# A token-routed kernel: the last block in four parts, the gated experts' weights kept on chip

### What is the reference?

```python
E, H = 8, 341                       # experts, hidden width; every token goes to TOP_K = 2 of them
w1, w3: [8, 341, 128]; w2: [8, 128, 341]
y(expert) = (silu(x @ w1.T) * (x @ w3.T)) @ w2.T
out = sum over the token's two experts of weight * y(expert)
```

### What does the change do?

Layers F and H now take the tokens in four parts of 16 tiles instead of two of 32. The eight spare tiles come once a part, so each of the two layers has 4 x (32 + 8) = 160 expert tiles instead of 144. The matrices w1 and w3 of all eight experts of F are loaded once and stay in SBUF; the loads per tile go. The first two products of an F tile now have tokens on partitions and 341 columns, one matmul each in place of three; three transposes and a ScalarE copy then put the hidden numbers on partitions for the third product. The bank that routing and graph convolution use in turn is guarded by a small new class. The planner's ranks follow the four parts. Layer B keeps its two halves.

```diff
-HALVES = ((0, 32), (32, 32))
-
-
-def half_tiles(h, top_k=2):
-
-    return top_k * HALVES[h][1] + SPARE
+PARTS = {1: ((0, 32), (32, 32)), 2: ((0, 16), (16, 16), (32, 16), (48, 16))}
+
+
+def part_tiles(h, top_k=2):
+
+    return top_k * PARTS[top_k][h][1] + SPARE
 
 
 def first_tile(h, top_k=2):
 
-    return sum(half_tiles(i, top_k) for i in range(h))
+    return sum(part_tiles(i, top_k) for i in range(h))
...
-    per_tile = m.act != "gelu"
+    per_tile = m.act == "relu"
     w_up = None if per_tile else sc.sb("w_up", [P, E, H])
+    w_gate = sc.sb("w_gate", [P, E, H]) if m.gated else None
     w_down = sc.sb("w_down", [P, E, C, D])
     b_down = None if m.gated else sc.sb("b_down", [P, E, D])
...
         loads.append((w_up[:, e, :], g_in[m.src + "_up"][e].rearrange("e d f -> d e f")))
+        if m.gated:
+            loads.append((w_gate[:, e, :], g_in[m.src + "_up3"][e].rearrange("e d f -> d e f")))
     for c, (f0, nf) in enumerate(m.chunks):
...
-    W_SLOTS = 4
-
-    def __init__(self, nc, sc, *args, ring, wt, weights_of, banks, room_free):
+    def __init__(self, nc, sc, *args, ring, banks, room_free):
         super().__init__(nc, sc, *args, ring, room_free=room_free)
-        self.wt, self.weights_of = wt, weights_of
-        self.w_in = sc.sems("F_w_in", self.W_SLOTS)
-        self.h_ready = sc.sem("F_h_ready")
+        self.h_ready, self.act_ready, self.h_turned = sc.sem("F_h_ready"), sc.sem("F_act_ready"), sc.sem("F_h_turned")
         self.cleared, self.gate_done = sc.sem("F_cleared"), sc.sem("F_gate_done")
-        self.pUp, self.pGate, self.pX, self.pY = banks[0], banks[1], banks[3], (banks[4], banks[2])
-        n = len(self.m.chunks)
-        self.xT, self.hT = [b[:, 0, :] for b in ring.xT], [b[:, 0:n, :] for b in ring.hT]
-        self.h = [b[:, 0:n * P] for b in ring.h]
+        self.pUp, self.pGate, self.pH, self.pX, self.pY = banks
+        self.xT, self.hT = [b[:, 0, :] for b in ring.xT], [b[:, 0:len(self.m.chunks), :] for b in ring.hT]
+        self.h, self.act_h = ([b[:, 0:self.m.hidden] for b in bufs] for bufs in (ring.h, ring.act_h))
 
     def turns_of(self, pairs):
         return 2 * pairs
@@ -2134,23 +2148,11 @@
         return 2 * pairs
 
     def sp(self, sp):
-        experts = TileExperts(sp, self.m, self.TILE_E, self.route.routed)
-
         def load(t):
             if t % 2 == 0:
                 self.load(sp, t // 2)
 
-        def load_weights(t):
-            e = experts.of(t, 0)
-            if t == 0:
-                self.room_free(sp)
-            if t >= self.W_SLOTS:
-                sp.wait_ge(self.gate_done, t - self.W_SLOTS + 1)
-            sp.dma_start(self.wt[t % self.W_SLOTS][:, :, :],
-                         self.weights_of[bass.ds(e, 1), :, :, :].rearrange("o p a f -> (o p) a f")
-                         ).then_inc(self.w_in[t % self.W_SLOTS], 16)
-
-        return {0: load, 13: load_weights}
+        return phases(load)
 
     def pe(self, pe):
         nc, m = self.nc, self.m
@@ -2166,39 +2168,46 @@
             nc.tensor.transpose(self.pX[:, 0:P], self.xt[pair % self.SLOTS][:, t % 2, X0:X0 + D],
                                 self.ident[:, :]).then_inc(self.turned, 1)
 
-        def product(t, a, bank):
+        def up(t):
+            e = experts.of(t, 0)
+            if t >= 1:
+                pe.wait_ge(self.h_ready, t)
+            nc.tensor.matmul(self.pUp[:, 0:m.hidden], self.xT[t % 2],
+                             self.w_up[:, bass.ds(e, 1), :].rearrange("p o f -> p (o f)"),
+                             start=True, stop=True)._wait_ge(self.xT_ready, t + 1).then_inc(self.up_done, 1)
+
+        def gate(t):
+            e = experts.of(t, 2)
+            if t >= 1:
+                pe.wait_ge(self.act_ready, t)
+            nc.tensor.matmul(self.pGate[:, 0:m.hidden], self.xT[t % 2],
+                             self.w_gate[:, bass.ds(e, 1), :].rearrange("p o f -> p (o f)"),
+                             start=True, stop=True)._wait_ge(self.xT_ready, t + 1).then_inc(self.gate_done, 1)
+
+        def turn_h(t):
+            pe.wait_ge(self.act_ready, t + 1)
+            if t == 0:
+                pe.wait_ge(self.cleared, 1)
+            else:
+                pe.wait_ge(self.hT_ready, t)
             for c, (f0, nf) in enumerate(m.chunks):
-                last = nc.tensor.matmul(bank[0:nf, c * P:(c + 1) * P], self.wt[t % self.W_SLOTS][:, a, f0:f0 + nf],
-                                        self.xT[t % 2], start=True, stop=True)
-            return last
-
-        def up(t):
-            pe.wait_ge(self.w_in[t % self.W_SLOTS], 16 * (t // self.W_SLOTS + 1))
-            pe.wait_ge(self.xT_ready, t + 1)
-            if t == 0:
-                pe.wait_ge(self.cleared, 2)
-            else:
-                pe.wait_ge(self.h_ready, t)
-            product(t, 0, self.pUp).then_inc(self.up_done, 1)
-
-        def gate(t):
-            if t >= 1:
-                pe.wait_ge(self.hT_ready, t)
-            product(t, 1, self.pGate).then_inc(self.gate_done, 1)
+                last = nc.tensor.transpose(self.pH[0:nf, c * P:(c + 1) * P], self.act_h[t % 2][:, f0:f0 + nf],
+                                           self.ident[:, :])
+            last.then_inc(self.h_turned, 1)
 
         def down(t):
             e = experts.of(t, 1)
-            if t >= 2:
-                pe.wait_ge(self.y_ready, t - 1)
+            if t >= 1:
+                pe.wait_ge(self.y_ready, t)
             for c, (f0, nf) in enumerate(m.chunks):
-                last = nc.tensor.matmul(self.pY[t % 2][:, 0:D], self.hT[t % 2][0:nf, c, :],
+                last = nc.tensor.matmul(self.pY[:, 0:D], self.hT[t % 2][0:nf, c, :],
                                         self.w_down[0:nf, bass.ds(e, 1), c, :].rearrange("p o d -> p (o d)"),
                                         start=(c == 0), stop=(c == len(m.chunks) - 1))
                 if c == 0:
                     last._wait_ge(self.hT_ready, t + 1)
             last.then_inc(self.down_done, 1)
 
-        return phases(None, turn, None, up, None, gate, None, None, None, down)
+        return phases(None, turn, None, up, None, gate, None, turn_h, None, down)
 
     def act(self, act):
         nc, m = self.nc, self.m
@@ -2213,33 +2222,38 @@
         def silu(t):
             act.wait_ge(self.up_done, t + 1)
             if t >= 2:
-                act.wait_ge(self.hT_ready, t - 1)
-            nc.scalar.activation(self.h[t % 2], self.pUp[:, 0:len(m.chunks) * P], ACT.Silu).then_inc(self.h_ready, 1)
+                act.wait_ge(self.act_ready, t - 1)
+            nc.scalar.activation(self.h[t % 2], self.pUp[:, 0:m.hidden], ACT.Silu).then_inc(self.h_ready, 1)
+
+        def turn_h(t):
+            act.wait_ge(self.h_turned, t + 1)
+            if t >= 2:
+                act.wait_ge(self.down_done, t - 1)
+            nc.scalar.activation(self.hT[t % 2], self.pH[:, 0:len(m.chunks) * P].rearrange("p (c q) -> p c q", q=P),
+                                 ACT.Copy).then_inc(self.hT_ready, 1)
 
         def finish(t):
             u = t // 2 % self.SLOTS
             if t % 2 == 0:
                 self.slot_free(act, t // 2)
             act.wait_ge(self.down_done, t + 1)
-            nc.scalar.activation(self.y[u][:, t % 2, :], self.pY[t % 2][:, 0:D], ACT.Copy,
+            nc.scalar.activation(self.y[u][:, t % 2, :], self.pY[:, 0:D], ACT.Copy,
                                  scale=self.weight[u][:, t % 2:t % 2 + 1]).then_inc(self.y_ready, 1)
 
-        return phases(None, None, turn, None, silu, None, None, None, None, None, finish)
+        return phases(None, None, turn, None, silu, None, None, None, turn_h, None, finish)
 
     def dve(self, dve):
         m = self.m
 
         def activate(t):
             if t == 0:
-                for bank in (self.pUp, self.pGate):
-                    dve.memset(bank[P // 2:P, 2 * P:3 * P], 0.0).then_inc(self.cleared, 1)
+                dve.memset(self.pH[P // 2:P, 2 * P:3 * P], 0.0).then_inc(self.cleared, 1)
             dve.wait_ge(self.gate_done, t + 1)
             dve.wait_ge(self.h_ready, t + 1)
             if t >= 2:
-                dve.wait_ge(self.down_done, t - 1)
-            n = len(m.chunks)
-            dve.tensor_tensor(self.hT[t % 2], self.h[t % 2].rearrange("p (c q) -> p c q", c=n),
-                              self.pGate[:, 0:n * P].rearrange("p (c q) -> p c q", c=n), ALU.mult).then_inc(self.hT_ready, 1)
+                dve.wait_ge(self.h_turned, t - 1)
+            dve.tensor_tensor(self.act_h[t % 2], self.h[t % 2], self.pGate[:, 0:m.hidden],
+                              ALU.mult).then_inc(self.act_ready, 1)
 
...
-    u = 3 * f + 1.0
-    due = [0, u - 1.2 * f, u - 1.2 * f + 0.3, u, u + 0.6, u + 0.7, u + 1.4, 0, 0, u + f + 0.9, u + f + 1.7, u + f + 2.1, u - f, u - 2.4 * f]
+    due = [0, 2 * f + 2.15, 2 * f + 2.3, 3 * f + 1.0, 3 * f + 1.6, 3 * f + 1.6, 3 * f + 2.2, 5 * f + 0.7, 5 * f + 1.0,
+           6 * f, 6 * f + 0.7, 6 * f + 1.1, 3 * f + 2.1]
```

(125 more changed lines are left out.)

215 lines of the change are left out of this document (99 added, 116 removed).

### What did one profiled run look like?

One profiled execution on the slowest core, in us unless ns is written; L12 is line 12 of the kernel. 1 busy time (PEld: TensorE's weight loads), 2 busy tenths in 40 slices (PEclk: granted clock), 3 DMA queues, 4 the chain that ended last, 5 costly groups with the idle time before them and its releaser, 6 DMA issues.

```text
span 1988.2 us, 40979 instructions
## 1 busy us (share of the span) xinstructions
PE 1512.4 (76%) x11638; PEld 1331.7 (67%) x11638; DVE 1157.5 (58%) x3602; ACT 899.7 (45%) x2580; POOL 995.5 (50%) x999
## 2 busy tenths in 40 slices
PE   2999995599938897999676549997989756930681
PEld 1777774499837796999544448996889646830681
DVE  5899985478866875555697854334852126630423
ACT  1444443266525442444495524443754325830451
POOL 2999970767435400111000767773247752577663
PEclk9999995599978998999886659997999967975796
DMA  9970005277727512666410127886458544431864
GB/s 215 256 167 2 2 1 133 82 211 218 205 83 225 185 28 68 188 190 191 119 49 1 62 88 229 240 240 222 119 169 239 150 150 121 145 106 54 261 209 148
DMA packets 256314, 286.79 MB, mean 144 GB/s; under 512 B 53343, under 2 KB 192955, under 8 KB 254947
## 3 DMA queue, kind: packets, MB, share of 16 engines
q1 hardware_dynamic: 230419, 224.20, 41.0%
q0 software_dynamic: 25680, 59.97, 8.7%
HBM read 185.50 MB, written 82.82 MB: 135 GB/s over the span
## 4 chain that ended last, share of the span: by engine, by line
PE 20%; POOL 6%; DVE 6%; DMA 6%; issue 5%; SPq 4%; ACT 3%; DVEq 0%; POOLq 0%; ACTq 0%
PE psum L2171 6%; POOL dram_H_rows L1850 4%; PE psum L2194 3%; DMA Z_xt<-dram_H_rows 2%; PE psum L1441 2%; SPq L2295 2%; PE psum L2325 2%; POOL dram_F_result L2256 1%; PE psum L2335 1%; DMA Z_part<-dram_H_result 1%; PE psum L1433 1%; SPq L2437 1%; PE psum L1289 1%; DMA Z_part<-dram_F_result 1%; PE psum L2166 1%
## 5 line engine op out<-in xcount | busy, mean ns | idle before, releaser
L2171 PE MATMUL psum<-Z_xT,Z_wt_F 128*128 128x128 f32 (+1 forms) x1728 | 232.5, 283 | 23.5 <-DVE Z_hT L2241 12.3
L2171 PEld LDWEIGHTS psum<-Z_xT,Z_wt_F 128*128 128x128 f32 (+1 forms) x1728 | 206.6, 184 | 31.0 <-DVE Z_hT L2241 16.2
L2256 POOL DMA_INDIRECT dram_F_result<-Z_y,Z_place x144 | 144.5, 1003 | 131.7 <-ACT Z_y L2224 99.6
L1850 POOL DMA_INDIRECT dram_F_rows<-Z_XM,Z_F_rows x128 | 123.6, 966 | 161.4 <-DVE Z_F_rows L1690 121.0
L2401 POOL DMA_INDIRECT dram_H_result<-Z_y,Z_place x144 | 143.9, 999 | 120.2 <-ACT Z_y L2366 85.0
L2241 DVE TENSOR_TENSOR Z_hT<-Z_h,psum 128x384 f32<-128x384 f32 x144 | 79.7, 553 | 150.3 <-PE psum L2171 122.7
L830 POOL TENSOR_TENSOR all_X<-all_X,all_L_ffn_bo 128x128 f32<-128x128 f32 x64 | 29.1, 455 | 242.7 <-DVE D_lnb L120 242.7
L116 DVE BATCH_NORM_STATS2 all_STATS<-all_X 128x6 f32<-128x128 f32 x512 | 122.6, 284 | 35.9 <-DMA all_X<-in_x 7.7
L1850 POOL DMA_INDIRECT dram_H_rows<-Z_XM,Z_H_rows x128 | 122.7, 959 | 39.0 <-issue 38.1
L2313 PE MATMUL psum<-all_ident,Z_xt 128*128 128x128 f32 x144 | 32.7, 313 | 131.9 <-DMA Z_xt<-dram_H_rows 129.3
L2194 PE MATMUL psum<-Fw_w_down,Z_hT 128*128 (+1 forms) x864 | 121.5, 279 | 6.9 <-ACT Z_y L2224 6.8
(11 more groups left out here) (411 smaller groups left out, 4345.7 us busy)
## 6 DMA issues: line engine op xcount, KB each, us to landing
Z_wt_F<-in_L_ffn_tile SPq DMA_DIRECT2D x144, 341.0 KB
D_wt<-dram_D_weights SPq DMA_DIRECT2D x64, 514.0 KB, 3.5
B_wt<-in_L_ffn_tile SPq DMA_DIRECT2D x80, 258.0 KB
Hw_b_up<-Hw_w_up SPq DMA_DIRECT2D x144, 128.0 KB
dram_F_rows<-all_blank SPq DMA_DIRECT2D x1, 9504.0 KB, 66.7
dram_H_rows<-all_blank SPq DMA_DIRECT2D x1, 9504.0 KB, 82.0
Z_xt<-dram_F_rows SPq DMA_DIRECT2D x72, 132.0 KB
Z_xt<-dram_H_rows SPq DMA_DIRECT2D x72, 132.0 KB
```

What stands on the lines that cost most here:

```text
L1850: pool.indirect_dma_start(self.rows.rearrange("n c -> (n c)").unsqueeze(1), bass.IndirectOffsetOnAxis(ap=self.ROWS[:, t, k:k + 1], axis=0) ...
L2171: last = nc.tensor.matmul(bank[0:nf, c * P:(c + 1) * P], self.wt[t % self.W_SLOTS][:, a, f0:f0 + nf], self.xT[t % 2], start=True, stop=True)
L2256: pool.indirect_dma_start(self.result, bass.IndirectOffsetOnAxis(ap=self.place[v][:, t % 2:t % 2 + 1], axis=0), self.y[u][:, t % 2, :], No ...
```

### What were the times without the change?

| what | value |
|---|---|
| median of 3 runs | 1998.14 us (1996.51 to 1999.56) |
| the profiled execution, its own time | 1990.01 us |
| its span in the profile | 1988.2 us |
| TensorE busy (matmul) | 1512.4 us, 76% |
| VectorE busy | 1157.5 us, 58% |
| ScalarE busy | 899.7 us, 45% |
| GpSimd busy | 995.5 us, 50% |
| mean granted TensorE clock | 0.871 of full speed |
| DMA | 286.79 MB, 144 GB/s in the mean |

### What did the forecast say?

Two engines, TensorE and GpSimd, were taken to limit the last 940 us in turns. 1142 + 500 + 261 + 39 = 1942 against a span of 1988, 46 us less; waits and clock made it 56: 1942 us, range 1902 to 1980.

### What happened to the run time?

The edit saved 3.0% of the run time.

The changed kernel takes 1939.59 us (median of 4 runs, 1931.35 to 1941.39), the kernel before beside it 1997.33 us; the ratio is 0.9704 with a 95% interval of 0.9673 to 0.9736.

The account below looks back on a forecast made before the run.

Parts of the forecast that it names:

- F starts at about 1142: Start of F: with 32 sends needed before the first rows instead of 64, it moves from 1182 to about 1142, 40 us earlier.
- A new F tile takes 2.34 us: F tile on TensorE: shorter products -0.15 us, three transposes +0.34, so 2.34 us instead of 2.15, 374 us for 160.
- The weight traffic is hardly waited for: F's weight loads: 49 MB of traffic goes, but it was hardly waited for.
- TensorE has 465 us of work in the F stage: F stage: 374 us of tiles plus an estimated 90 us beside them make 465, and 500 with stalls.
- GpSimd's 450 us of sends fit into the F stage: F stage: GpSimd needs about 450 us there, so it fits within the stage's 500.
- H takes 220 us for 80 pairs of tiles: H stage: 80 pairs at 2.75 us each take 220 us, plus 41 for the last lone dispatch, shrunk from 82.
- The tail of 39 us: End of the kernel after H: the tail of 39 us was to stay as it was.
- The side work: Beside F's tiles: for three F parts and three G and H parts, an estimated 90 us of TensorE time.
- Fewer waits for a dispatch, and so a higher clock: Whole kernel: fewer dispatch waits and a higher clock moved the likeliest saving from 46 us to 56.
- The way to a loss: F stage: side chains of three parts hold F at 3.5 us a tile, 560 us, giving about 2012 us; slower 0.07.

### Why the prediction held, and where its steps missed

The main cause of the gain of 58 us is the division into four parts, in two effects that add up. First, F's tiles start once 32 sends of rows are made instead of 64: at 1134 instead of 1185 us. Put back alone, the late start cost 37 us. Second, side work (adding F's results, graph convolution, norms, logits, routing) leaves the H stage: three parts of four now have theirs beside F's tiles, where before only one half of two did. With the third part's side work moved back behind F, and its dispatch with it, the kernel lost 43 us. With both put back it took 2017.25 us, 78 us more than the changed kernel and 19 more than the kernel before beside it. Against these gains stands the new F layer: put alone into the kernel with two halves, it made that 12 us slower (1.0058 of before, interval 1.0032 to 1.0083). All else that four parts bring comes to 7 us of cost, which is not clear of noise; it holds the 16 added tiles of each layer on one side, less idle time in F and a shorter end on the other.

- **F starts at about 1142, some 40 us earlier.** Right: 1134. The edge layer itself ended 7.5 us earlier too, at 1132, which the sum did not have.
- **A new F tile takes 2.34 us of TensorE instead of 2.15.** The sign was right and the size near: 2.25 against 2.11 in plain tiles, so 0.14 us more and not 0.19. With the old layer and four parts the kernel took 1925.14 us, 14 us less than the change, though the intervals of the two ratios overlap.
- **The weight traffic is hardly waited for.** Right: with 341 KB a tile loaded again in the four-part kernel, TensorE waited 7.5 us for weights in a stage of 452.
- **TensorE has 465 us of work in the F stage, and stalls make it 500.** Too long: 467 us. TensorE was busy in 443 us of it and idle for 24, not 35.
- **GpSimd's 450 us of sends fit into the F stage.** This step failed. Only 323 sends lie in it, and 60 of H's 128 dispatch sends came after H's first tile: 28 of part 2 with the 32 of part 3. The sum of the H stage had only the 32.
- **H takes 220 us for 80 pairs of tiles and 41 for a last dispatch in which nothing else goes on: 261.** Too short: the H stage was 328 us, some 299 of them ahead of the tail as the sum counts it. GpSimd has 222 sends in the stage, 283 us with the gaps between them, and waits 28 more for results. The 28 sends that were left out are 35 us at 1.26 us each, an estimate, of the 38 that were missing. The last dispatch did get half as long, 34 sends after the last routing instead of 64, but it did not stand alone: with 11 sends of results among them it took 56 us, and TensorE was busy for half of that. What its half length is worth no run shows. That part 2's tiles can begin ahead of it is worth nothing: with these tiles held until part 3 was dispatched too, the kernel took 1939.97 us, the same time.
- **The tail of 39 us stays.** It shrank by 10, to some 29: from the last send of results to the end it is 19 us instead of 29, as only a fourth and no longer a half of the results can be left to add.
- **The side work was counted only as a cost to F.** The gain of 43 us from having the third part's side work out of the H stage had no name in the sum; it came in through the rate of 2.75 us a pair, taken from a stretch with no side work.
- **Fewer waits for a dispatch, and so a higher clock, were given 10 us.** This term had no working. The mean granted clock rose from 0.871 to 0.912, and in the H stage from 0.77 to 0.85. What that is worth alone no run shows.
- **The way to a loss, side chains that hold F at 3.5 us a tile.** It did not come: 467 us for 160 tiles are 2.9 us each.

The span came out at 1134 + 467 + 328 = 1929 us, the sum had 1142 + 500 + 300 = 1942. It came so near because the F stage was put 33 us too long and the H stage 28 us too short, and the 10 us added for waits and clock covered most of the 13 that were left. That is luck. The range was right; the account of where the time would lie was not.

### What carries over to other kernels?

Where two stages meet and GpSimd, VectorE and TensorE take turns as the limit, look at how much of the next stage's preparation can stand beside this stage's full engine. Finer parts paid at the start (fewer sends before the first tile, 37 us) and at the seam (the routing of most parts is done before the next layer begins, 43 us). Undo such a change piece by piece: here the piece that was meant to save traffic cost 12 us, and having the last part but one ready early was worth nothing. Ask of each such run what it left in place: holding the tiles back did not make the last dispatch longer, so it says nothing of that dispatch. Loads that are hardly waited for, 7.5 us at a DMA share of 0.74, are no reason to give the full engine more work.

### What did the runs show of the hardware?

In the four-part kernel the F stage's DMA share was 0.74 and 213 GB/s with weights loaded per tile, and 0.29 and 87 GB/s without. GpSimd's sends of F's results took 1.01 and 1.00 us each, so beside the heavier traffic they were about 1% longer. TensorE kept a granted clock of 0.99 through the 467 us of the changed F stage, where it was busy 95% of the time; in its H stage, with TensorE busy 64% of the time, the clock was 0.85, and 0.76 in the last dispatch, where it was busy half the time. A new transpose lasted 272 ns, and three in a row took 0.33 us of the full engine, from the start of the first to the start of what followed.
